# Two-layer transformer block on one core: the second attention's maxima begin beside product 10 instead of product 8

## The chip, the cores and the metric

The kernel runs on one core of a Trainium2 chip. The metric is the device time of one execution in microseconds (us), taken as the median of several runs.

## The reference, cut to what matters

The program computes four sub-layers on 1024 tokens of width 512 in float32, each in the form x + layernorm(f(layernorm(x))): a latent attention, a gated feed-forward layer, a multi-head attention with 32 heads of width 16, and a linear layer with dequantized weights. The third of them holds the change:

```python
qkv = x @ attn_qkvw + attn_qkvb                 # 512 -> 3 * 512
scores = einsum('bhqd,bhkd->bhqk', q, k) * scale  # 32 heads, 1024 x 1024
probs = softmax(scores)
ctx = einsum('bhqk,bhkd->bhqd', probs, v)
y = ctx @ attn_ow + attn_ob
```

There is no mask: every query looks at all 1024 keys.

## The kernel before, in words

The program is a row of stages. The change touches one, `mha_heads`, the second attention; the latent attention, the feed-forward layer with its loop inside the first block, and the norm in front of the second attention come before it, and `mha_tail` (output projection, two norms, the linear layer) follows inside the same block of instructions.

**Precision.** A matrix product is made of three matmuls, high by high, high by low and low by high parts of the two operands.

**The products.** `Products` makes Q, K and V. Products 0 to 15 (NQK = 16) give Q and K in pieces of 128 rows by 512 tokens, products 16 to 23 (COUNT = 24) give V. Each is 12 matmuls of 512 columns (four steps k, three matmuls each, line 1528). They use four PSUM banks in turn. ScalarE copies each result of Q and K out with its bias, the high part into a ring of four places in SBUF (line 1540) and, from product 4 on, the full value into a second ring (line 1544), from which GpSimd makes the low part (line 1557). SyncE stores both parts to DRAM (line 1571). So product n waits for the copy of product n - 4, and the copy of product n waits for the stores of product n - 4 (`part_out`). V is copied by ScalarE (line 2086) and stays in SBUF. Products 0 and 1 are issued at the end of the stage before, all others at the head of `mha_heads`.

**The stacks.** The heads are worked in 8 groups of four (GROUPS = 8). A group's Q and K are loaded back from DRAM into a stack each (`load_stacks`, line 1874, 12 DMAs), three stacks deep. For group 0 the loads of one row half are issued by SyncE behind the stores of products 0 to 3, the other half by ScalarE. SyncE then waits until the stacks have landed before it issues the store of product 4.

**The maxima.** The softmax needs the maximum of each query's scores before it takes exponentials. A maximum is one matmul of 48 rows, 128 queries by 512 keys (`maximum`, line 2009), into one of three PSUM banks, and one VectorE reduction over the bank (`take_one`, line 2103). There are 64 for a group, 512 in all, numbered in order. Every 32 give the offsets of half a group's queries: VectorE joins and transposes them (lines 2112 and 2118), and SyncE writes them into the Q stack as one more row (`put_max`, line 1895). So the scores that are computed for the exponentials come out with the maximum subtracted.

**The units.** A unit is 128 keys by 512 queries for the four heads of a group: four score matmuls of 49 rows (line 2026) into two double banks, two exponentials on ScalarE (line 2073), and four matmuls by V that add up over the keys (`mix`, line 2041), which are issued one unit later. There are 16 units in a group, 128 in all.

**The order of the work.** TensorE's order is written out. Beside each product from FROM on stand six maxima, two after step 0, two after steps 1 and 2, two after step 3 (`maxima_beside`). FIRST = 6 * (COUNT - FROM) counts these. The others are spread evenly over units 0 to 115, so that the last is issued AHEAD = 4 units before it is due (`maxima_at`, `maxima_before`):

```python
return min(FIRST - (-unit * (TOTAL - FIRST) // (UNITS - NT - AHEAD)), TOTAL)
return max(6 * (n - FROM) + 2 * (part + 1), 0)
```

With the rounding up, a unit gets four maxima or three: up to two behind the first pair of scores, one more ahead of the mixing matmuls in a unit of four, and one left over that is issued first in the next unit. A maximum waits until the one three before it has been reduced, and the first of a group waits for the group's stacks. VectorE follows the same counts: the maxima in order, with the joins, the transposes and the reciprocals of the softmax sums set among them by `maxima_at`.

Of the kernel before, what the change touches and what calls it, by code (L numbers as in the profile page):

```python
# [1805 lines left out]
def mha_heads(nc, io, scratch, later, shares, products, place, finish):  # L1806

    with ExitStack() as ctx:
# [6 lines left out]
        HALF_MAX = 4 * NT  # L1815
        NMAX = NHALF * HALF_MAX
        TOTAL = NMAX * GROUPS
        FROM = 8
        FIRST = 6 * (products.COUNT - FROM)
        AHEAD, INVERTED = 4, 6  # L1820
        STACK_DMAS = 12
# [41 lines left out]
        def maxima_beside(n, part):  # L1863

            return max(6 * (n - FROM) + 2 * (part + 1), 0)

# [281 lines left out]
def two_layers(nc, io, out_dram):  # L2148
    with ExitStack() as ctx:
# [10 lines left out]
        with ExitStack() as first:  # L2160
# [37 lines left out]
            with ExitStack() as layer:  # L2198
# [45 lines left out]
                def finish(ctx, banks, started):  # L2244

                    return mha_tail(nc, ctx, ident, x, later, shares, out_dram, at, banks, started)

                mha_heads(nc, io, scratch, later, shares, products, place, finish)


# [60 lines left out]
```

How the kernel before makes its waits and increments, by code:

```python
def wait(engine, semaphore, value):  # L60
    if isinstance(value, int) and value <= 0:
        return
    engine.wait_ge(semaphore, value)
# [57 lines left out]
        @block.tensor  # L122
        def _(pe):
            def transposes(t):
                pe.wait_ge(h_ready, t + 1)
                wait(pe, ht_used, t - 1)
                for k in range(ND):
                    last = nc.tensor.transpose(pt[t % 2][:, k, :], hn[:, t % 2, k * P:(k + 1) * P], ident[:])
                last.then_inc(ht_ready, 1)
            for t in range(NT):
                if project is not None:
                    wait(pe, y_used, t - 1)
                    project(pe, t, py[t % 2]).then_inc(y_ready, 1)
                if hT is not None and t:
                    transposes(t - 1)
            if following is not None:
                pe.wait_ge(ht_used, NT // 2)
                for n in range(2):
                    following.product(pe, n, range(ND))
            if hT is not None:
                transposes(NT - 1)
# [1 line left out]
        @block.scalar  # L144
        def _(act):
            n = 0
            for t in range(NT):
                while n < min(norms * (t + 1) + ahead, norms * NT):
                    act.wait_ge(var_ready, n + 1)
                    nc.scalar.activation(std[:, n % 2:n % 2 + 1], mv[:, n % 2, 1:2], ACT.Sqrt,
                                         bias=eps[:, 0:1]).then_inc(std_ready, 1)
                    n += 1
# [539 lines left out]
        def high_free(engine):  # L692
            engine.wait_ge(mix_ready, 2 * PAIRS)
```

## Time and profile before

| | us |
|---|---|
| median of 3 runs | 1545.38 |
| lowest and highest | 1543.84, 1546.88 |
| the profiled execution | 1553.79 |
| its span | 1551.8 |
| TensorE, VectorE, ScalarE busy in the span | 1469.8, 1011.3, 820.9 |
| mean granted clock of TensorE, as a share of full | 0.974 |

All times of the rows below are of the profiled execution, in us from the start of its span. Its own time is 2.0 us more than its span and 8.4 us more than the median. TensorE's granted clock has two levels, 1.0 (2.4 GHz) and 0.5 (1.2 GHz).

How to read it: "busy" is time in which an engine executes; for matmuls the ends are modelled and neighbours overlap, so that starts are safer than durations. PE is TensorE's matmuls, PEld its weight loads, DVE VectorE, ACT ScalarE, POOL GpSimd, SPq SyncE's DMA issues. In the timeline a row can gather several equal instructions; its first number is the start of the first, "x2" their count, and what stands in brackets is the idle time before and who ended it.

### The profile page before, as it was taken

The page shows a single profiled execution, that of the slowest core. Times are in us where ns is not written, and L with a number is a line of the kernel's source. Part 1 is how long each engine was busy: PE and PEld are TensorE (multiplying, and loading weights), DVE is VectorE, ACT ScalarE, POOL GpSimd, SP SyncE. Part 2 cuts the span into 40 slices and gives each one's busy share as a digit, 9 for nine tenths or more (in the row PEclk, how much of TensorE's full clock was granted, in tenths as well). Part 3 has the DMA queues.
Part 4 walks back from the last instruction along what each step waited for, and adds up shares of the span by engine and source line. Part 5 has one row for each costly group of instructions (what it writes and reads, how often), then busy time and mean ns, then how long its engine had stood idle before and what let it go on. Part 6 is the DMA issues. An engine that isn't in the chain of part 4 may idle for free. (4 is left out here: it accounts for less than half of the span.)

```text
span 1551.8 us, 22470 instructions
## 1 busy us (share of the span) xinstructions
PE 1469.8 (95%) x8030; PEld 968.6 (62%) x8030; DVE 1011.3 (65%) x1993; ACT 820.9 (53%) x1487; POOL 292.1 (19%) x276
## 2 busy tenths in 40 slices
PE   6876999999999999999999999998999999999998
PEld 4654667777776676777888888786553333333355
DVE  5753666666666666665574343563787999999555
ACT  4424666666666666653222222223216888888854
POOL 1772111111111111100000000003310243433231
PEclk9987999999999999999999999999997999999999
DMA  4143122222121222115422210106730344430001
GB/s 143 55 163 112 45 66 87 88 69 69 65 72 66 66 71 67 42 35 197 153 73 82 78 65 21 55 12 166 189 57 5 70 84 83 84 67 20 16 12 53
DMA packets 65522, 117.23 MB, mean 76 GB/s; under 512 B 14670, under 2 KB 34766, under 8 KB 64126
## 3 DMA queue, kind: packets, MB, share of 16 engines
q1 hardware_dynamic: 65060, 114.90, 25.3%
q10 hardware_dynamic: 288, 0.79, 0.4%
q8 instruction: 65, 1.06, 0.3%
q14 instruction: 45, 0.37, 0.1%
q0 software_dynamic: 64, 0.11, 0.0%
HBM read 82.78 MB, written 29.66 MB: 72 GB/s over the span
## 5 line engine op out<-in xcount | busy, mean ns | idle before, releaser
L2103 DVE TENSOR_REDUCE ah_minus_half<-ah_ring 128x1 f32<-128x512 f32 x512 | 322.6, 681 | 60.7 <-PE ah_ring L2009 57.1
L991 DVE CUSTOM_DVE_ANT_0 mh_score<-mh_score,mh_mask 128x128 f32<-128x128 f32 (+7 forms) x256 | 195.8, 765 | 180.3 <-PE mh_score L802 180.2
L2073 ACT ACTIVATE ah_probs<-ah_score 128x1024 f32<-128x1024 f32 x256 | 247.8, 1023 | 59.2 <-PE ah_score L2026 58.7
L912 ACT ACTIVATE mh_probs<-mh_score,mh_minus_max 128x128 f32<-128x128 f32 (+7 forms) x256 | 189.9, 742 | 39.5 <-DVE mh_minus_max L991 35.6
L2009 PE MATMUL ah_ring<-ah_k_stack,ah_q_stack 48*128 48x512 f32 x512 | 174.6, 460 | 11.4 <-DMA ah_k_stack<-qk_scratch 6.4
L2009 PEld LDWEIGHTS ah_ring<-ah_k_stack,ah_q_stack 48*128 48x128 f32 x512 | 79.1, 188 | 166.7 <-DVE ah_minus_half L2103 149.7
L1066 POOL TENSOR_TENSOR h_lo<-mh_pe,h_hi 64x512 fp32r<-64x512 f32 x64 | 81.9, 1280 | 458.0 <-ACT h_hi L898 454.4
L2026 PE MATMUL ah_score<-ah_q_stack,ah_k_stack 49*128 49x512 f32 x512 | 154.5, 445 | 1.7 <-ACT ah_probs L2073 1.3
L800 PE MATMUL mh_score<-shared,h_hi 128*128 128x512 f32 (+3 forms) x384 | 151.9, 395 | 3.1 <-ACT mh_probs L912 3.0
L2041 PE MATMUL ah_mix<-ah_probs,ah_v 128*32 128x512 f32 x1024 | 139.8, 619 | 0.6 <-ACT ah_probs L2073 0.6
L802 PE MATMUL mh_score<-shared,h_lo 128*128 128x512 f32 (+3 forms) x384 | 132.6, 345 | 0.0
L801 PE MATMUL mh_score<-shared,h_hi 128*128 128x512 f32 (+3 forms) x384 | 131.8, 343 | 0.0
L811 PE MATMUL mh_turn<-ident,mh_probs 128*128 128x128 f32 x672 | 107.9, 278 | 6.5 <-DVE mh_high_turned L1000 6.1
L800 PEld LDWEIGHTS mh_score<-shared,h_hi 128*128 128x128 f32 x384 | 73.1, 190 | 60.5 <-ACT mh_probs L912 36.8
L922 ACT COPY mh_high_turned<-mh_turn 128x128 f32<-128x128 f32 (+3 forms) x128 | 54.6, 427 | 99.2 <-PE mh_turn L816 99.2
L837 PE MATMUL mh_mix<-mh_high_turned,ck 128*64 128x512 f32 (+3 forms) x512 | 103.3, 526 | 0.2 <-ACT mh_high_turned L922 0.2
L811 PEld LDWEIGHTS mh_turn<-ident,mh_probs 128*128 128x128 f32 x672 | 76.0, 141 | 27.2 <-issue 22.7
L1000 DVE COPY mh_high_turned<-mh_turn 128x512 f32<-128x512 f32 x128 | 88.0, 687 | 3.6 <-PE mh_turn L811 2.0
L2026 PEld LDWEIGHTS ah_score<-ah_q_stack,ah_k_stack 49*128 49x128 f32 x512 | 73.8, 189 | 19.8 <-ACT ah_probs L2073 13.5
L816 PE MATMUL mh_turn<-ident,mh_probs 128*128 128x128 f32 x480 | 84.4, 274 | 0.0
L802 PEld LDWEIGHTS mh_score<-shared,h_lo 128*128 128x128 f32 x384 | 73.1, 190 | 6.9
L801 PEld LDWEIGHTS mh_score<-shared,h_hi 128*128 128x128 f32 x384 | 73.7, 192 | 5.8
(243 smaller groups left out, 2769.5 us busy)
## 6 DMA issues: line engine op xcount, KB each, us to landing
mh_w<-in_w_pairs SPq DMA_DIRECT2D x16, 896.0 KB, 5.5
x<-in_w_inner SPq DMA_DIRECT2D x14, 768.0 KB, 4.1
pe_scratch<-fr_pe_out SPq DMA_DIRECT2D x4, 2048.0 KB, 6.6
mh_pe<-pe_scratch SPq DMA_DIRECT2D x16, 512.0 KB, 4.0
mh_spread<-inverse_scratch SPq DMA_DIRECT2D x64, 128.0 KB, 2.9
a_scratch<-mh_mixed SPq DMA_DIRECT2D x32, 256.0 KB, 2.5
x<-a_scratch SPq DMA_DIRECT2D x8, 1024.0 KB, 6.2
qk_scratch<-ai_ring SPq DMA_DIRECT2D x32, 256.0 KB, 2.9
```

The lines of the kernel that those rows point to most:

```text
L800: nc.tensor.matmul(out, q_hi[:, i % 2, e, q], m["kt_hi"][e][:, k], start=True, stop=False)
L801: nc.tensor.matmul(out, q_hi[:, i % 2, e, q], m["kt_lo"][e][:, k], start=False, stop=False)
L802: last = nc.tensor.matmul(out, q_lo[:, i % 2, e, q], m["kt_hi"][e][:, k], start=False, stop=True)
L811: last = nc.tensor.transpose(turn_ps[0][:, j, :], probs[:, s % 2, j * P:(j + 1) * P], ident[:])
L837: last = nc.tensor.matmul(mix_ps[e * CR:(e + 1) * CR, q0:BANK], m["ck"][:, j, 0:CR], high_turned[:, j, e, q0:BANK], start=j == 0, stop=j = ...
L912: nc.scalar.activation(probs[:, s % 2, 0:width], score_ps[s % 2][:, base:base + width], ACT.Exp, bias=minus_max[:, s % 4:s % 4 + 1], scale ...
L991: nc.vector.tensor_tensor_reduce(out=scores, in0=scores, in1=mask[:, S - width:S], scale=-1.0, scalar=3e38, op0=ALU.add, op1=ALU.min, accu ...
L2009: return nc.tensor.matmul(ring[:, m % 3, :], q_stack[a][stack_rows(p, PARTS), c, t * P:(t + 1) * P], k_stack[a][stack_rows(p, PARTS), c, h ...
L2026: last = nc.tensor.matmul(score_ps[c][:, p, :], k_stack[a][rows, c, j * P:(j + 1) * P], q_stack[a][rows, c, half * BANK:(half + 1) * BANK] ...
L2041: last = nc.tensor.matmul(mix_ps[rows, :], v[j][:, 4 * g * 2 * HD + 32 * head:4 * g * 2 * HD + 32 * head + 32], probs[:, 2 * (u % 2) + c, ...
L2073: nc.scalar.activation(probs[:, 2 * (u % 2) + c, :], score_ps[c][:].rearrange("p e n -> p (e n)"), ACT.Exp, scale=MHA_SCALE).then_inc(prob ...
L2103: nc.vector.reduce_max(minus_half[:, m:m + 1], ring[:, m % 3, :], AX.X, negate=True).then_inc(max_taken, 1)
```

## The change

FROM, the first product that has maxima beside it, goes from 8 to 10. FIRST is worked out from it and goes from 96 to 84. Nothing else is edited.

```diff
         HALF_MAX = 4 * NT
         NMAX = NHALF * HALF_MAX
         TOTAL = NMAX * GROUPS
-        FROM = 8
+        FROM = 10
         FIRST = 6 * (products.COUNT - FROM)
         AHEAD, INVERTED = 4, 6
         STACK_DMAS = 12
```

Products 8 and 9 then have no maxima beside them, product 10 has maxima 0 to 5, and each product up to 23 six more. 428 maxima in place of 416 are spread over units 0 to 115.

## Rows read from the trace of the kernel before

**Rows 1.** The page: busy time of the engines, and the largest group of VectorE

```profile
PE 1469.8 (95%) x8030; PEld 968.6 (62%) x8030; DVE 1011.3 (65%) x1993; ACT 820.9 (53%) x1487; POOL 292.1 (19%) x276
...
L2103 DVE TENSOR_REDUCE ah_minus_half<-ah_ring 128x1 f32<-128x512 f32 x512 | 322.6, 681 | 60.7 <-PE ah_ring L2009 57.1
```

**Rows 2.** Waits from 1056 to 1164: total us, times, longest us

```profile
PEld ah_ring L2009 <- DVE ah_minus_half L2103: 16.8, 46, 0.4
...
PE ah_ring L2009 <- DMA ah_k_stack<-qk_scratch: 6.4, 1, 6.4
```

**Rows 3.** Timeline of the products without maxima: start us, duration us, engine, line, tiles

```profile
1064.21 0.47 PE L1528 MATMUL ah_score<-h_hi,ai_w_hi 128*128 128x512 f32 x1 [1.67 <-PEq L87]
...
1081.10 0.39 PE L1528 MATMUL ah_score<-h_hi,ai_w_lo 128*128 128x512 f32 x1
```

**Rows 4.** Timeline of the products with maxima, up to the first unit

```profile
1087.85 0.80 PE L2009 MATMUL ah_ring<-ah_k_stack,ah_q_stack 48*128 48x512 f32 x2 [6.36 <-DMA ah_k_stack<-qk_scratch]
...
1091.43 0.49 PE L2009 MATMUL ah_ring<-ah_k_stack,ah_q_stack 48*128 48x512 f32 x2
...
1094.09 0.50 PE L2009 MATMUL ah_ring<-ah_k_stack,ah_q_stack 48*128 48x512 f32 x2
...
1096.13 0.50 PE L2009 MATMUL ah_ring<-ah_k_stack,ah_q_stack 48*128 48x512 f32 x2
...
1098.77 0.49 PE L2009 MATMUL ah_ring<-ah_k_stack,ah_q_stack 48*128 48x512 f32 x2
...
1159.75 0.50 PE L2009 MATMUL ah_ring<-ah_k_stack,ah_q_stack 48*128 48x512 f32 x2
...
1163.86 0.50 PE L2026 MATMUL ah_score<-ah_q_stack,ah_k_stack 49*128 49x512 f32 x2 [0.25 <-ACT ah_v L2086]
```

**Rows 5.** Stretches around the wait: length, busy by engine, clock, DMA share, GB/s

```profile
1081.40:1083.00 1.60, 0.09 (x1) 0.00 (x0) 0.00 (x0) 1.60 (x3) 1.48 (x2) 1.00 1.06 131
...
1084.50:1086.00 1.50, 0.00 (x0) 0.00 (x0) 0.00 (x0) 0.00 (x0) 1.42 (x2) 0.53 0.96 117
...
1091.50:1093.00 1.50, 1.50 (x8) 0.79 (x7) 1.04 (x2) 0.14 (x1) 0.00 (x0) 1.00 1.10 235
```

**Rows 6.** Timeline of two units at full clock

```profile
1276.48 0.49 PE L2009 MATMUL ah_ring<-ah_k_stack,ah_q_stack 48*128 48x512 f32 x1
...
1278.59 0.50 PE L2009 MATMUL ah_ring<-ah_k_stack,ah_q_stack 48*128 48x512 f32 x1
...
1279.13 2.48 DVE L2103 TENSOR_REDUCE ah_minus_half<-ah_ring 128x1 f32<-128x512 f32 x4 [0.23 <-PE ah_ring L2009]
...
1281.30 0.50 PE L2009 MATMUL ah_ring<-ah_k_stack,ah_q_stack 48*128 48x512 f32 x1
```

**Rows 7.** Timeline, starts of unit 6 and of unit 116

```profile
1185.04 0.50 PE L2009 MATMUL ah_ring<-ah_k_stack,ah_q_stack 48*128 48x512 f32 x1
...
1455.93 0.50 PE L2009 MATMUL ah_ring<-ah_k_stack,ah_q_stack 48*128 48x512 f32 x1
```

**Rows 8.** Timeline, starts of units 2, 3 and 4

```profile
1170.14 0.79 PE L2009 MATMUL ah_ring<-ah_k_stack,ah_q_stack 48*128 48x512 f32 x1
...
1174.01 0.79 PE L2009 MATMUL ah_ring<-ah_k_stack,ah_q_stack 48*128 48x512 f32 x1
...
1178.17 0.79 PE L2009 MATMUL ah_ring<-ah_k_stack,ah_q_stack 48*128 48x512 f32 x1
```

**Rows 9.** Stretches among the first units, columns as in rows 5

```profile
1167.00:1168.00 1.00, 1.00 (x5) 0.68 (x4) 1.00 (x2) 0.97 (x2) 0.00 (x0) 0.50 0.00 0
...
1184.00:1186.00 2.00, 2.00 (x16) 0.83 (x15) 1.78 (x4) 1.44 (x3) 0.00 (x0) 1.00 0.00 0
```

**Rows 10.** Timeline of SyncE's queue and of ScalarE, in the products

```profile
1087.83 1.81 SPq L1571 DMA_DIRECT2D qk_scratch<-ai_ring  x4
...
1092.86 0.69 ACT L1540 ACTIVATE ai_ring<-ah_score,ai_bias 128x512 fp32r<-128x512 f32 x1 [9.82 <-PE ah_score L1528]
...
1106.94 0.69 ACT L1540 ACTIVATE ai_ring<-ah_score,ai_bias 128x512 fp32r<-128x512 f32 x1 [2.93 <-PE ah_score L1528]
```

## The prediction

> **What bounds the kernel now.** I read the page first. TensorE is busy for 95% of the span, VectorE for 65%, and VectorE's largest group is the 512 maxima of the second attention, 681 ns each in the mean [rows 1]. The page alone can't say what moving a maximum is worth: it depends on how much of its cost lies beside other work in the place that it leaves and in the place that it goes to. So I read the two places apart.
>
> First place, the waits in the products' stretch. TensorE stood for 6.4 us in one wait, for the stacks of the first group, and waited 46 times for VectorE, at most 0.4 us each [rows 2]. So the largest loss there is one DMA, and it stands in front of the very first maximum, in the middle of product 8.
>
> Then the timeline. Without maxima a product is 12 matmuls at an even pitch: from 1064.21 to 1081.10 lie 74 steps (75 matmuls, product 2 to the first three of product 8), so 0.228 us each and 2.74 us a product [rows 3]. The first maximum starts at 1087.85, when the stacks have landed [rows 4]. With six maxima a product takes (1159.75 - 1094.09) / 14 = 4.69 us, and the first unit of the attention starts at 1163.86 [rows 4]. The granted clock stands beside it: it was full, 2.4 GHz, when the wait began, at half, 1.2 GHz, from about 1084.5, still in the wait, and full again from 1091.5 [rows 5].
>
> Second place, the units. A unit starts with the maximum that the one before left over; two of them in a row take 2.11 us with three maxima and 2.71 us with four [rows 6]. The fourth stands alone ahead of the mixing matmuls, and the step of 0.59 us is what one more maximum costs here. I test this on the whole stretch: from unit 6 (1185.04) to unit 116 (1455.93) [rows 7] lie 110 units and 394 maxima, that is 64 units of four and 46 of three, by the code's rounding: 64 x 2.70 + 46 x 2.12 = 270.3 us, against 270.9 measured. The model holds within 0.6 us.
>
> **The change, part by part.** FROM goes from 8 to 10, so products 8 and 9 lose their six maxima each and FIRST goes from 96 to 84. The number of maxima, matmuls and DMAs stays. All 12 maxima that move go into units 0 to 115; since the last maximum still belongs to unit 116, the rate there rises from 416/116 = 3.59 to 428/116 = 3.69 a unit: 80 units of four and 36 of three in place of 68 and 48.
>
> *Twelve maxima out of the products.* (4.69 - 2.74) / 6 = 0.325 us each, 3.90 us in all [rows 3, 4]. Gain 3.9.
>
> *The wait for the stacks.* Their loads are issued behind the stores of products 0 to 3 and depend on nothing that moves, so they land at 1087.85 as before. TensorE comes to the first maximum 24 matmuls later (the rest of product 8, product 9, a third of product 10): 1081.33 + 24 x 0.228 = 1086.81. The wait of 6.52 us (from the end of the last pitch) becomes 1.04, and 5.48 us of it are now product work. Gain 5.5.
>
> *The clock.* Behind the wait, maxima and six matmuls took 1091.43 - 1087.85 = 3.58 us, against 2.04 for the same work at full clock (1096.13 - 1094.09) [rows 4]. After a wait of 1 us I expect no fall. Gain 1.5; the other bound is 0, if it falls as before. With the other bound the sum is 1.5 us worse.
>
> Together the first unit starts 10.9 us earlier: in the new order the pair at 1087.85 stands in product 10 where it stood at 1098.77, and all behind it to 1163.86 is the same work, so 1087.85 + 65.09 = 1152.94 [rows 4].
>
> *Twelve maxima into the units.* 12 x 0.58 = 7.0 us: eleven of them in units 6 to 115, one in the first six, where the low clock makes its price smaller, about 0.3 by the units of four and of three there (1178.17 - 1174.01 = 4.16 and 1174.01 - 1170.14 = 3.87 us) [rows 8]. Loss 6.7 to 7.0; I take 7.0. VectorE is not yet the bound: four reductions take 2.48 us of the 2.70 [rows 6], and never more than two units of four stand together, before as after.
>
> *What is queued behind.* Products 8 and 9 are done by about 1086, but their results leave PSUM only when the staging ring is free: ScalarE's copy of product 8 waits for the store of product 4, and SyncE issues that only behind the stacks, at 1087.83 [rows 10]. Product 12 needs that copy. In the trace it ran at 1092.86, released by TensorE, so that store had landed by then; the next three copies follow at the products' pitch, that of product 11 at 1106.94 [rows 10]. The new kernel needs the copies of 8 and 11, each with 1.3 us for its two parts, when products 12 and 15 start: at about 1087.85 + 3.79 + 4.69 = 1096.3 and 1110.4. Even by these upper bounds (1094.2, 1108.2) nothing is late. Cost 0. If that cover were gone, each us of a store's landing would be a us on the path.
>
> *The maxima's due times.* Maximum m keeps its time in the products (both orders start at 1087.85 with 0.78 us each), so group 0's offsets are ready as before, about 1114 and 1140. In the units the offsets of half a group are ready up to 3 units later than before: for the third half at unit 3, 13 units ahead of need, for the last at unit 116 as before, 4 ahead. SyncE's queue holds nothing else late for it. Cost 0. The last twelve units and the tail are the same instructions.
>
> Sum: -3.9 - 5.5 - 1.5 + 7.0 = -3.9 us. The profiled execution took 1553.79 us (span 1551.8), 8.4 us above the median of the runs, 1545.38; its successor would be 1549.9 (span 1547.9), and the median 1545.38 - 3.9 = **1541.5 us**.
>
> **The rivals.** A measurement of this kernel tells about 0.2%, 3.1 us, from no change.
>
> A: *the gain is half hidden.* For: the 6.5 us wait is that of one profiled execution, and the runs shown are shorter; a DMA that lands 2 us sooner takes 2 us off the gain. The clock may stay low behind the shorter wait (then -2.4). And if the units ran by VectorE's rate, 2.70 / 4 = 0.675 us a maximum, the loss would be 8.1 (then -2.8). Against: the count over 110 units fits 0.58. Time 1542.5 to 1545. Chance 0.32.
>
> B: *slower: the wait isn't there to be used.* Place: the first maximum's wait for the stacks. Price: with wait w the change is 7.0 - 3.9 - min(w, 5.5), less 1.5 where w is long enough to drop the clock. It crosses zero at w = 3.1 and is worth +3.1, 1548.5 us, at w = 0. For: the loads moved 131 GB/s while the DMA engines were full [rows 5], and such a stretch may go faster in another run. Against: w was 6.5 in the only row. Over 0.2% longer takes a wait of nearly nothing, or half of one and a longer stretch of low clock at the first units: chance 0.06.
>
> C: *the clock at the first units.* The clock was at half at 1167 and full by 1184 [rows 9], and units 2 to 5 took 1185.04 - 1170.14 = 14.9 us where they would take 9.6 at full clock [rows 7, 8]. The new order has one maximum more in these four units and starts them 10.9 us earlier. If the fall stays out or is short, up to 5.3 us more are gained, 1536.2 to 1539; a longer one costs about 1.6 us for each unit more. For: the units before it are only loosely filled. Against: the same gaps (table load, first exponentials) stand there. Chance of the gain 0.08, of a loss that brings the time back to no change 0.04.
>
> D: *a maximum in the units is nearly free.* A maximum uses 48 rows of the array; one on the other row half than the matmul beside it could share its pass. At most it would then add one pitch of 0.228 us, 2.7 in all, so -10.9 + 2.7 = -8.2 and 1537.2 us. The Trainium skill (TensorE: Matmul & The Clock Gate, "Part 3: Packing small matmuls") says that matmuls on different row groups of the array run at the same time. This trace doesn't bear it out for the maximum that counts: the fourth of a unit stands alone, with no score beside it, and cost 0.59 [rows 6]. Chance 0.03.
>
> **How the numbers follow.** Forecast with its own small spread (1540 to 1542.2): 0.47. Faster by over 0.2%: 0.47 + C's gain 0.08 + D 0.03 = 0.58. Within 0.2%: A 0.32 + C's loss 0.04 = 0.36. Slower 0.06. The range for eight in ten goes from 1538.0, which leaves out D and most of C, to 1545.0, which takes in A and leaves out B.
>
> **What would show it.** In the new profile: the wait for the stacks at 1.0 us and no half clock between 1084 and 1091; first maximum still at 1087.85; the first unit's start near 1152.9; units still 2.1 and 2.7 us, 80 of four; unit 116 at about 1452; ScalarE's copy of product 8 before 1094. Wrong would be a copy of products 8 to 11 that TensorE waits for at 12 to 15, a unit of four above 2.75 us, or a stack landing that moved.

## The result and the profile after

The changed kernel is faster by about 0.4%. Its median is 1540.14 us against 1546.6 us for the kernel before, over 8 runs of each, and the ratio is 0.9959 with a 95% interval from 0.9945 to 0.9973. A second measurement later gave 0.9951 (0.9932 to 0.9970). In microseconds these are -6.3 and -7.6. The forecast was -3.9 us, 1541.5 us. The time lies in the range of 1538 to 1545 and on the forecast side, but the gain is larger than forecast by two to four microseconds. That the times themselves lie only 1.4 us apart is in part luck: the forecast was counted from 1545.38, the median of three runs, and from the 1546.6 of eight runs it would have been 1542.7.

The profiled execution has a span of 1540.6 us. First the timeline of the changed kernel in the stretch of the products, with the last matmul ahead of the first maximum, the first maximum, the first score of the first unit and the last maximum; these answer to [rows 3], [rows 4] and the second of [rows 7].

```profile
1083.59 0.39 PE L1528 MATMUL ah_score<-h_hi,ai_w_lo 128*128 128x512 f32 x1
...
1083.90 0.50 PE L2009 MATMUL ah_ring<-ah_k_stack,ah_q_stack 48*128 48x512 f32 x2
...
1148.97 0.50 PE L2026 MATMUL ah_score<-ah_q_stack,ah_k_stack 49*128 49x512 f32 x2 [0.25 <-ACT ah_v L2086]
...
1446.16 0.49 PE L2009 MATMUL ah_ring<-ah_k_stack,ah_q_stack 48*128 48x512 f32 x1
```

The bracket on the first maximum is gone: the matmul before it ends its pitch at 1083.82, and the maximum starts 0.08 us later, where [rows 4] had a wait of 6.4 us. The whole program up to the products ran 3 us earlier in this execution, which has nothing to do with the change, so I count from the start of product 2 (1061.25 here, 1064.21 in [rows 3]). From there to the first unit it takes 87.7 us, before 99.7: 11.9 us less, forecast 10.9. From the first unit to the last maximum it takes 297.2 us, before 292.1: 5.1 us more, forecast 6.7 to 7.0.

The stretches of the changed kernel around the first maximum and in the first units, with the columns of [rows 5]:

```profile
1084.00:1090.00 6.00, 6.00 (x24) 3.50 (x25) 4.75 (x8) 3.29 (x6) 1.84 (x2) 1.00 0.92 247
...
1152.00:1155.00 3.00, 3.00 (x15) 0.93 (x12) 2.32 (x4) 2.17 (x3) 0.00 (x0) 0.50 0.02 5
...
1167.00:1170.00 3.00, 2.92 (x21) 1.05 (x17) 2.79 (x5) 2.20 (x3) 0.00 (x0) 1.00 0.01 3
```

The clock stays full at the first maximum. At the first units it falls as before, but for 13.7 us in place of 17.1. That is most of why the units cost only 5.1 us more in this pair of executions: shorter low clock, not cheaper maxima (experiment 7 has the price without low clock).

ScalarE's copies of products 8 and 10, which answer to [rows 10]:

```profile
1086.64 0.69 ACT L1540 ACTIVATE ai_ring<-ah_score,ai_bias 128x512 fp32r<-128x512 f32 x1 [6.86 <-DMA qk_scratch<-ai_ring]
...
1096.41 0.69 ACT L1540 ACTIVATE ai_ring<-ah_score,ai_bias 128x512 fp32r<-128x512 f32 x1 [6.16 <-DMA qk_scratch<-ai_ring]
```

They are now released by a DMA, the stores of products 4 and 6, and no longer by TensorE. So the ring did become the copies' limit, as the prediction looked for, but product 12 needs the first of them at 1092.4 and product 14 the other at 1101.8, and neither is late.

### The profile page after: what moved, and what is told of

Same layout as the page of the kernel before. It is cut to its first block and busy times, and to the rows that moved or that the text cites. A ratio compares the mean times of both kernels' runs of the same rounds, so it can differ in the third digit from the quotient of the medians.

```text
span 1540.6 us, 22470 instructions
## 1 busy us (share of the span) xinstructions
PE 1461.6 (95%) x8030; PEld 964.0 (63%) x8030; DVE 1010.8 (66%) x1993; ACT 820.4 (53%) x1487; POOL 292.2 (19%) x276
## 5 line engine op out<-in xcount | busy, mean ns | idle before, releaser
L800 PEld LDWEIGHTS mh_score<-shared,h_hi 128*128 128x128 f32 x384 | 73.0, 190 | 60.2 <-ACT mh_probs L912 36.5
L1512 POOL TENSOR_TENSOR ai_w_lo<-ai_w,ai_w_hi 128x512 fp32r<-128x512 f32 x10 | 12.9, 1293 | 340.7 <-ACT ai_w_hi L1507 340.1
```

Source lines behind the costliest of these rows:

```text
L800: nc.tensor.matmul(out, q_hi[:, i % 2, e, q], m["kt_hi"][e][:, k], start=True, stop=False)
```

## The experiments

All ratios are to the kernel before, run beside the experiment on the same chip; 0.001 is 1.55 us. "TensorE's pitch" of a product without maxima is 0.228 us a matmul as in [rows 3] in all of them.

**1. Move the twelve maxima, leave the wait.** The cap takes the maxima of products 22 and 23 away and gives them to the units.

```diff
-        FIRST = 6 * (products.COUNT - FROM)
+        FIRST = 84
...
-            return max(6 * (n - FROM) + 2 * (part + 1), 0)
+            return min(max(6 * (n - FROM) + 2 * (part + 1), 0), FIRST)
```

> Maxima still begin at product 8, but only 84 stand beside products (products 22 and 23 have none) and 428 go into the units: twelve maxima move as in the change, and the wait for the stacks stays where it was. My theory (a maximum costs 0.325 us beside a product, 0.58 us in a unit): the wait of 6.4 us and the low clock behind it stay, the first unit starts 3.9 us earlier, the units take 7.0 us more, the time is 3.1 us above the kernel before (ratio 1.0020). Rival, the units run by VectorE's rate of 0.675 us a maximum: plus 4.2 us (1.0027). Rival, moving maxima into the units is free or a gain and made the change's result: zero or below (1.0000 or less).

Measured: 1.0016 (1.0004 to 1.0029), so +2.5 us. That excludes that moving maxima into the units was the gain; the two estimates of their net price, 3.1 and 4.2 us, both lie in the interval. The timeline of this kernel, first maximum, first unit and last maximum:

```profile
1085.75 0.79 PE L2009 MATMUL ah_ring<-ah_k_stack,ah_q_stack 48*128 48x512 f32 x2 [3.71 <-DMA ah_k_stack<-qk_scratch]
...
1162.64 0.50 PE L2026 MATMUL ah_score<-ah_q_stack,ah_k_stack 49*128 49x512 f32 x2 [0.68 <-ACT ah_v L2086]
...
1454.92 0.50 PE L2009 MATMUL ah_ring<-ah_k_stack,ah_q_stack 48*128 48x512 f32 x1
```

And its stretches behind the wait, TensorE alone (busy, clock, DMA share, GB/s):

```profile
1086.00:1090.00 4.00, 4.00 (x10) 0.50 0.88 304
1090.00:1094.00 4.00, 4.00 (x12) 0.50 1.07 132
1094.00:1098.00 4.00, 4.00 (x11) 0.50 1.02 244
1099.00:1103.00 4.00, 4.00 (x18) 1.00 1.04 152
```

Two things are to be seen. The wait is shorter, 3.7 us against 6.4 in [rows 2], in the same place of the same order. And the clock stays low for 13.7 us, against 6.8 in the trace before, with TensorE busy all the time behind the wait: 10 to 12 matmuls in four microseconds against 18. At full clock the stretch from the first maximum to the first unit would be 65.07 (the changed kernel's, above) + 9.38 (two more products) - 3.90 (twelve maxima) = 70.55 us; it took 76.89. So the low clock cost 6.3 us here, against 1.6 us in the trace before (76.01 - 74.45).

**2. Remove the wait, leave the units.** FROM 10, but a pair of maxima behind each of the four steps from product 18 on, so that 96 stand beside the products as before.

```diff
-        FROM = 8
-        FIRST = 6 * (products.COUNT - FROM)
+        FROM = 10
+        PAIRED = 18
+        FIRST = 6 * (products.COUNT - FROM) + 2 * (products.COUNT - PAIRED)
...
-            return max(6 * (n - FROM) + 2 * (part + 1), 0)
+            if n < FROM:
+                return 0
+            done = 6 * (n - FROM) + 2 * max(n - PAIRED, 0)
+            return done + 2 * (part + 1 if n >= PAIRED else max(part, 1))
...
-                for part, steps in enumerate(((0,), (1, 2), (3,))):
+                for part, steps in enumerate(((0,), (1,), (2,), (3,))):
...
-                until = maxima_beside(n + 1, 2) if n + 1 < products.COUNT else FIRST if n < products.COUNT else TOTAL
+                until = maxima_beside(n + 1, 3) if n + 1 < products.COUNT else FIRST if n < products.COUNT else TOTAL
```

> Maxima begin at product 10, but 96 stand beside products: six beside products 10 to 17, eight beside 18 to 23 (a pair behind each of the four steps). The units are those of the kernel before. Only the wait's term is left. My theory: wait 0 to 1 us, no low clock behind it, twelve maxima still cost 0.33 us each beside products: 5.5 + 1.5 = 7.0 us below the kernel before (ratio 0.9955), up to 8.5 if the wait was 7 us without the change (0.9945). Products with eight maxima take 5.36 us. Rival, the stacks' wait is shorter in unprofiled runs: 3 to 4 us below (0.9977), no further than the change itself.

Measured: 0.9949 (0.9934 to 0.9964), -7.9 us. The gain of the change is all here, and this kernel is on the median no slower than the change: the wait and the clock behind it carry the result, 7.9 us together (5.6 to 10.2) where I expected 7.0. By the prices the twelve maxima in the units take some of it back; these runs are too few to show that. The rival of a shorter wait in other runs (3 to 4 us) is out.

**3. Half the change.** FROM = 9 alone.

> Half the change: FROM 9, FIRST 90. My theory: six maxima leave the products (minus 1.95 us), the wait shrinks by one product (minus 2.74 us) to 3.6 us, six maxima more in the units (plus 3.5 us): 1.2 us below the kernel before (0.9992), 2.7 below (0.9983) if the clock no longer falls in the shorter wait. Rival, the wait is already gone with one product less: the same as or better than FROM 10.

Measured: 0.9961 (0.9945 to 0.9976), -6.0 us. I expected 1.2 to 2.7 us, and missed it; the rival's number came, the same as FROM 10. Its trace says why:

```profile
1084.72 0.50 PE L2009 MATMUL ah_ring<-ah_k_stack,ah_q_stack 48*128 48x512 f32 x2 [1.79 <-DMA ah_k_stack<-qk_scratch]
```

The wait is 1.8 us. It is not 3.6, as I expected, and it is not gone either, as the rival had it; and the clock does not fall in it. From the first maximum to the first unit it took 69.76 us, one product (4.69 us) more than the changed kernel's 65.07, with nothing lost to the clock. So in this execution, with the wait shortened by one product, the clock's loss is already gone. FROM 9 and FROM 10 can't be told apart by these runs; by my terms and the mean landing of the stacks (see below) they differ by 1 us or less.

**4. The kernel before, profiled once more.** No edit.

> The kernel before once more, for its profile alone. In two executions with FROM 8 the stacks landed 23.6 and 21.0 us after the start of product 2, TensorE waited 6.5 and 3.9 us, and the clock stood low for 6.8 and 13.6 us around and behind the wait. If the wait is a thing of every execution, it is 3.5 to 6.5 us here, and the clock falls in it; the low stretch behind it should differ in length. Rival: the wait of 6.5 us was an accident; then 0 to 2 us and no low clock there.

```profile
1081.80 0.80 PE L2009 MATMUL ah_ring<-ah_k_stack,ah_q_stack 48*128 48x512 f32 x2 [5.17 <-DMA ah_k_stack<-qk_scratch]
...
1158.18 0.50 PE L2026 MATMUL ah_score<-ah_q_stack,ah_k_stack 49*128 49x512 f32 x2 [0.25 <-ACT ah_v L2086]
...
1446.83 0.50 PE L2009 MATMUL ah_ring<-ah_k_stack,ah_q_stack 48*128 48x512 f32 x1
```

The wait is there again, 5.2 us, with a low clock of 6.8 us around it that cost 76.38 - 74.45 = 1.9 us. This execution is 11.6 us shorter than the first one (span 1540.2). Of that, 10.3 us less low clock at the first units (6.8 in place of 17.1) made the stretch of the units 3.4 us shorter, 288.7 against 292.1.

**5. The changed kernel, profiled once more.** No edit.

> The changed kernel once more. The products of 8 and 9 cover 22.6 us from product 2 on, so the wait for the stacks is 0 to 1 us and the clock stays full from product 2 to the first unit. Rival: the low clock falls there by chance in other executions, as it does at the first units; then it is seen here about as often as with FROM 8.

The first maximum came at 1085.94, 0.09 us behind the last matmul of the product's step, and from there to the first unit (1151.01) it was 65.07 us again, so at full clock. In all nine profiles of kernels with FROM 10 or 12, those of the experiments below among them, the wait is 0.2 us or less and the clock full behind it.

**6. Load the exponential's table early.**

```diff
+        early = sb("early", [P, 1])
...
+            nc.scalar.activation(early[:], products.bias[:, 0:1], ACT.Exp)
             for t in range(NT):
                 act.wait_ge(products.ready, products.NQK + t + 1)
```

> The changed kernel with one exponential of one column issued on ScalarE ahead of the copies of V, so that the load of the exponential's table (1.28 us) no longer stands between the last product and the first exponential. Theory: the first units start filled 1.3 us sooner, and the gaps in which the clock falls there get smaller: 1.3 us below the changed kernel without the clock's part, up to 4 us below with it (ratio to the kernel before 0.9950 to 0.9930). Rival: the first units wait for something else, the time stays that of the changed kernel (0.9959).

Measured: 0.996 (0.9941 to 0.9979): nothing gained over the changed kernel, though by the runs alone the smallest gain that I expected, 1.3 us (0.9950), isn't excluded. The profile speaks for the rival. It has the first exponential 0.5 us behind the first score in place of 1.3, and the last maximum no sooner for it; its units (292.4 us, no low clock in them) take what those of experiment 1 take with the table load in place and no low clock (292.3). TensorE waits there for VectorE to free a bank for the next maximum, 219 times and at most 0.8 us each.

**7. The next step of the same edit.** FROM = 12 alone, where no wait is left to fill.

> FROM 12, FIRST 72: twelve maxima more leave the products and go to the units, and there is no wait for the stacks left to fill. My theory: minus 3.9 us beside the products, plus 7.0 us in the units: 3.1 us above the changed kernel, so 3 us below the kernel before (ratio 0.9980). Rival, the unit's price is less than 0.58 us on the mean (the two pairs of runs that moved twelve maxima and left the wait alone gave 1.6 and 2.5 us in place of 3.1): 1.5 to 2.5 us above (0.9970 to 0.9975).

Measured: 0.9977 (0.9965 to 0.9990), so 2.8 us above the changed kernel's 0.9959 and 4.0 above its second measurement, 0.9951. Beyond the wait, moving maxima out of the products costs, as the prices say. Its first unit and last maximum:

```profile
1147.29 0.50 PE L2026 MATMUL ah_score<-ah_q_stack,ah_k_stack 49*128 49x512 f32 x2 [0.25 <-ACT ah_v L2086]
...
1447.04 0.50 PE L2009 MATMUL ah_ring<-ah_k_stack,ah_q_stack 48*128 48x512 f32 x1
```

This gives the cleanest reading of the price of a maximum in the units, since several profiles have no low clock there: 416 maxima take 285.7 us (experiment 9), 428 take 292.3 (experiment 1), 440 take 299.8. That is 6.6 and 7.5 us for twelve, against 7.0 forecast.

**8. More maxima beside the products.** The edit of experiment 2 with PAIRED = 10: eight beside each product, FIRST 112.

> Maxima begin at product 10, eight beside each product (a pair behind each of the four steps), 112 in all, 400 in the units. My theory: each of the 28 maxima that leave the units gives back 0.58 us and costs 0.335 us beside a product: 6.9 us below the changed kernel, 10.8 below the kernel before (ratio 0.993). Products take 5.36 us each, first unit 9.4 us later than in the changed kernel, units 16.2 us shorter. Rival, VectorE becomes the bound of the products (eight reductions take 5.2 us) and whatever is late there adds up: products of 5.6 us or more, gain over the changed kernel 3 us or less.

Measured: 0.997 (0.9954 to 0.9986), -4.6 us in place of -10.8. The products did as expected: 74.4 us from the first maximum to the first unit is 9.3 more than 65.07. The rival of a VectorE bound falls. The loss is in the units, at one wait in unit 23. SyncE's loads of the stack and the maximum that waited, in the timeline:

```profile
1205.54 1.51 SPq L1878 DMA_DIRECT2D ah_q_stack<-qk_scratch  x3
1207.09 1.36 SPq L1878 DMA_DIRECT2D ah_k_stack<-qk_scratch  x3
1208.49 1.35 SPq L1878 DMA_DIRECT2D ah_q_stack<-qk_scratch  x3
1209.89 1.35 SPq L1878 DMA_DIRECT2D ah_k_stack<-qk_scratch  x3
...
1220.19 0.80 PE L2013 MATMUL ah_ring<-ah_k_stack,ah_q_stack 48*128 48x512 f32 x2 [3.69 <-DMA ah_k_stack<-qk_scratch]
```

Group 3's stack takes the place of group 0's, so its loads are issued behind group 0's last scores and behind what stands ahead of them in SyncE's queue. Maxima that run further ahead reach that stack before it has landed: with 112 beside the products, maximum 192 is due in unit 23; with 96 in unit 26, with 84 in unit 29. TensorE waited 3.7 us, and the clock was low for 6.8 us around it. (This profile also has 17.1 us of low clock at the first units. That is seen without any wait for a stack too, as in the trace before, and is not counted here.) Neither my expectation nor the prediction's part on due times had looked at the early end of this window.

**9. The clock's term by itself.** The kernel before with 20 unused matmuls ahead of the wait.

```diff
+                if m == 0:
+                    for _ in range(20):
+                        nc.tensor.matmul(mix_ps[:], products.w_hi[0][:, 0, 0:P], products.h[0][:, 0, 0:BANK], start=True, stop=True)
                 if n == 0:
                     pe.wait_ge(stacks_in[a], 16 * (STACK_DMAS * (g // DEPTH + 1) + 2))
```

> The kernel before with 20 matmuls of 512 columns (0.228 us each, 4.6 us, into a PSUM bank that nothing uses yet, results unused) ahead of the wait for the first group's stacks. The wait stays, only the clock behind it should stay full, since TensorE is busy for most of it. It measures the clock's term by itself. My theory after the profiles of three executions with FROM 8 (the low clock behind the wait cost 1.6, 1.9 and 6.3 us): about 3 us below the kernel before (ratio 0.998). By the 1.5 us of the prediction: 0.999. Rival, the low clock there is made good by something later, or the median execution hasn't got it: 1.000.

Measured: 0.9994 (0.9981 to 1.0006), -0.9 us, with an interval from -2.9 to +0.9.

```profile
1079.13 4.69 PE L2009 MATMUL ah_mix<-h_hi,ai_w_hi 128*128 128x512 f32 x20
...
1084.64 0.50 PE L2012 MATMUL ah_ring<-ah_k_stack,ah_q_stack 48*128 48x512 f32 x2 [0.82 <-DMA ah_k_stack<-qk_scratch]
...
1159.08 0.50 PE L2029 MATMUL ah_score<-ah_q_stack,ah_k_stack 49*128 49x512 f32 x2 [0.25 <-ACT ah_v L2089]
```

The filling works: the first unit starts 74.44 us behind the first maximum, the full-clock figure to 0.01 us. But the time says 1 us, near the prediction's 1.5 and below the 3.3 that the three profiles with FROM 8 give on the mean (1.6, 1.9, 6.3). In an execution whose stacks land early, the 20 matmuls also hold TensorE too long: they end 21.8 us behind the start of product 2, and by the landings of the fourteen profiles that hides about 0.3 us on the mean. Experiment 2 gives the term from the other side: its 7.9 us less the 4.8 of the wait (see below) leave 3.1 us, with an interval from 0.8 to 5.4. The size of this term stays open between 1 and 3 us.

**10. Eight maxima beside only the last ten products.** PAIRED = 14, FIRST 104.

> FROM 10 with six maxima beside products 10 to 13 and eight beside 14 to 23: FIRST 104. With FIRST 112 the first maximum of group 3 came at unit 23 and found its stack still loading (3.7 us of wait, then low clock). With 104 it comes at unit 25, 4 us later. Theory: no wait there, eight maxima fewer in the units than with FIRST 96 (minus 4.6 us), 2.7 us more beside products: 2 us below FROM 10 with FIRST 96, ratio 0.9936. Rival: the wait comes with this order too, ratio 0.996 to 0.997.

Measured: 0.9935 (0.9919 to 0.9951), median 1536.3 us, -10.1 us, as expected (0.9936): clearly below the kernel before, and below the changed one in the median, though the intervals of the two overlap. The trace has no wait for a stack in the units:

```profile
1157.98 0.50 PE L2030 MATMUL ah_score<-ah_q_stack,ah_k_stack 49*128 49x512 f32 x2 [0.24 <-ACT ah_v L2090]
...
1438.85 0.50 PE L2013 MATMUL ah_ring<-ah_k_stack,ah_q_stack 48*128 48x512 f32 x1
```

280.9 us for 408 maxima, on the same line as the others (0.59 us each from 408 to 440).

**11. The same wait attacked in SyncE's queue.** FIRST 112 again, with the reload put first.

```diff
             for g in range(1, GROUPS):
+                if DEPTH <= g + 2 < GROUPS:
+                    reload_stacks(g + 2, range(2))
                 put_max(g, 1)
                 shares.put(sp, g - 1, 1, out, out_taken)
-                if DEPTH <= g + 2 < GROUPS:
-                    reload_stacks(g + 2, range(2))
```

> Eight maxima beside each product from 10 on, FIRST 112, and SyncE issues the reload of a stack ahead of the group's offsets and of the output's moves, as soon as the group that held it is done: about 8 us sooner. Theory: group 3's stack lands by about 1212 in place of 1220, before its first maximum at 1216, the wait of 3.7 us and the low clock behind it go, and the sum of the first expectation for FIRST 112 holds: 8 to 10.8 us below the kernel before, ratio 0.993 to 0.995. Rival: the offsets behind the reload come late in their turn, or another wait follows: 0.997 as before.

Measured: 1.0263 (1.0246 to 1.0280), 41 us slower. The rival's mechanism held, another wait followed, but at far more than its number of 0.997. From the waits of this kernel in the units (total us, times, longest):

```profile
POOL as_c L1628 <- DMA as_spread<-inverse_mha_scratch: 210.6, 12, 64.8
PEld ah_ring L2013 <- DVE ah_minus_half L2107: 154.1, 188, 9.0
ACT ah_probs L2077 <- PE ah_score L2030: 89.9, 104, 9.4
DVE ah_minus_half L2107 <- PE ah_ring L2013: 40.1, 88, 2.1
DVE as_inverse L1612 <- DMA as_sums<-ah_out: 33.2, 5, 9.2
...
PE ah_ring L2013 <- DVE ah_minus_half L2107: 29.4, 5, 8.5
```

Read from the bottom: TensorE waited five times, up to 8.5 us, for VectorE to reduce a maximum, and VectorE stood five times, up to 9.2 us, ahead of a reciprocal of the softmax sums whose DMA SyncE issued later than before (5.5 to 7.0 us behind ScalarE's copy of that output, where experiment 8 has 0 to 1.9 us for the same five). Around each such stop the clock is low, for 10 to 17 us, five times. In experiment 8 the reload was late once; in front of the queue it made another transfer late five times.

**12. The change once more.**

> The changed kernel once more against the kernel before. The terms as the profiles of all runs now give them: minus 3.9 us (maxima out of two products), minus 4.8 us (the wait, 4.9 us on the mean of ten executions, to 0.1), minus 1 to 3 us (the clock behind it), plus 6.6 to 7.0 us (units): minus 2 to minus 5 us, ratio 0.9987 to 0.9967. The first measurement was 0.9959 with an interval from 0.9945 to 0.9973. If the terms are all, this one comes out at 0.997 or above; if it is 0.996 again, about 2 us of the gain are in none of them.

Measured: 0.9951 (0.9932 to 0.9970). Again 0.996 or lower, so the first result was no chance, and by the expectation's own test some of the gain lies outside the terms as they stood there.

## Why the prediction was right, and where its sizes were off

**Maxima out of the products, 3.9 us: right.** Products with six maxima keep 4.69 us (65.07 us from the first maximum to the first unit in three profiles of the changed kernel, 69.76 with one product more).

**The wait, 5.5 us: right in kind, a little large for the mean.** It was read from one execution. In the fourteen profiles of all kernels the stacks landed between 20.3 and 23.6 us after the start of product 2, 22.0 on the mean (taken from SyncE's store of product 4, which is issued when they have landed); the trace before had the latest. Products 2 to 8's first step take 17.1 us, so FROM 8 waits 4.9 us on the mean; 22.6 us of work cover it with FROM 10, and 0.1 us is left where I had 1.0. That takes about 0.7 us off the forecast gain. Experiments 2 and 3 show that this place carries the result, and 2 that nothing else is needed. The wait was put too high and the clock behind it, it seems, too low, so that their sum of 7.0 us came closer to the measured 7.9 than its parts had earned.

**The clock, 1.5 us: probably undersized.** The prediction took the cost of the one execution that it had. The low clock is not always 6.8 us long there: 6.8, 6.8 and 13.7 us in three profiles with the wait, at a cost of 1.6, 1.9 and 6.3 us, and absent in all with FROM 9 and above. The runs too speak for a larger term: with the mean granted clock and span of each run, (1 - clock) x 2 x span is its time at low clock, 65 us on the mean of 80 runs of the kernel before and 53 us in 14 runs of the changed one, and among those 80 runs a microsecond more of low clock goes with 0.34 us more of time (correlation 0.74). Twelve microseconds less are 4 us by that slope. This is a correlation, and it counts low clock at every place: the runs of experiments 2 and 9, which touch only the wait and the clock behind it, have 7.4 and 7.5 us less of it than the kernel before, 2.5 us by the slope. Experiment 9, which was made to measure the term alone, gave 0.9 us with an upper end of 2.9, and 0.3 more if what the filling hides is added. Its interval reaches below zero. So the direction rests on the profiles, the size is not settled, and it is the only term found that can carry the missing two to three microseconds; that it does is not shown. The Trainium skill (TensorE: Matmul & The Clock Gate, "HAM oscillation — how this bites in real kernels") describes waits for a DMA between bursts of matmuls as what brings the clock down again and again. The rows of experiment 1 agree with it: a wait of 3.7 us, and half clock from 1085.4, still in the wait.

**Maxima into the units, 7.0 us: right.** 6.6 and 7.5 us for twelve in profiles without low clock there. The pitches didn't change: at full clock 2.12 us in the median for a unit with three maxima, 2.70 with four. In the runs the net of moving twelve maxima was +2.5 (experiment 1), +1.6 (experiment 2 to the change) and +2.8 us (the change to experiment 7), or +0.3 and +4.0 for the last two by the second measurement of the change, against 3.1 by the prices; all hold it in their uncertainty. One reading of the prediction was wrong, at no cost: "never more than two units of four stand together, before as after" is true before, but by the code's rounding three stand together eight times with FIRST 84. The unit of four keeps its 2.70 us there, so VectorE did not become the bound.

**Queue and due times, 0: right.** The copies came to hang on the stores but are not late, and no offsets were. The prediction bounded only the copies of products 8 and 11; the one of product 10 turned out to have the least slack, about 4 us.

**The rivals.** A, the hidden gain: its premise of a shorter wait was in part true (4.9 in place of 6.5 us) but the gain was not smaller for it. The clock did not stay low behind a shorter wait (experiment 3), and a maximum in the units did not cost VectorE's 0.675 us. B is out: the wait is in every profile with FROM 8. C: the low clock at the first units is a matter of the execution: 17.1 and 6.8 us with the same kernel before, 13.7, 6.8 and 0 with the same changed one. It makes single profiles incomparable and is no effect of the change that these runs could show. D is out by the price of 0.55 to 0.62 us a maximum. The unit of rows 6 that starts at 1278.59 shows what shares and what doesn't:

```profile
1278.60 0.73 PE L2026 MATMUL ah_score<-ah_q_stack,ah_k_stack 49*128 49x512 f32 x2
...
1279.87 0.50 PE L2009 MATMUL ah_ring<-ah_k_stack,ah_q_stack 48*128 48x512 f32 x1
```

The first maximum, at 1278.59, starts within 0.01 us of a score on the other row half; the fourth, at 1279.87, has no score beside it and puts the mixing matmuls off.

With the mean of the three profiles with FROM 8 (3.3 us for the clock) the sum would be -3.9 - 4.8 - 3.3 + 6.8 = -5.2 us, inside both intervals; with experiment 9's 0.9 to 1.2 us it is -2.8 to -3.1, outside both.

## What to carry to other kernels

Putting independent work ahead of the instruction that waits can gain twice: once by the wait that it fills, once by the clock that then doesn't fall. Beyond the end of the wait it gains nothing more; here FROM 9 and 10 end near the same time and FROM 12 gives half the gain back. Price a moved instruction in both places by counting pitches over many repetitions, and check both ends of its window: not only that it isn't late for its user, but that it isn't so early that its own input hasn't arrived. One profile gives a DMA wait and a low-clock stretch only as one draw: look at several before the size of either enters a sum.

## What the runs showed of the hardware that was not expected

The length of a low clock behind a wait varies, with TensorE fully busy: at half clock for 13.7 us in one execution and 6.8 in two others, at the same place of nearly the same order. Of these, 13.3 us lay behind the wait in the first and 3.6 and 4.5 us in the others. At the first units the profiles have from 0 to 17 us of it, though TensorE is busy for over nine tenths of the time before it falls and the longest wait there is 0.25 us. Much of the difference between runs of one kernel here (1542.6 to 1553.4 us before, correlation 0.74) goes with it. And matmuls of 48 and 49 rows on different row halves start together, as the rows at 1278.59 show.
